# Rows and records padded to whole multiples of 64 bytes in a routed mixture-of-experts kernel

## The chip, the cores and the metric

The kernel runs on one core of one Trainium2 chip. The metric is the device time of one execution, in microseconds. Traces are of one profiled execution; the engines are called TensorE (PE in rows, PEld its weight loads), VectorE (DVE), ScalarE (ACT), GpSimd (POOL) and SyncE (SP, which only issues DMAs here).

## The reference

x is 16 batches of 512 tokens with 128 features. A small modulation network gives six vectors per batch (shift, scale and gate for each of two layers); the gates are kept away from zero. Everything is float32.

```python
mod = (silu(c) @ wmod).reshape(16, 6, 1, -1)
sa, ca, ga, sb, cb, gb = ...            # ga, gb: sign kept, magnitude at least 0.25
h = layernorm(x) * (1 + ca) + sa
x = x + ga * attn(h)                    # a decayed linear memory with 2 heads of 64, plus h itself
h = layernorm(x) * (1 + cb) + sb
x = x + gb * ffn(h)

def ffn(x):                             # 8 experts, hidden size 256, the best 2 for each token
    topk_logits, topk_idx = top_k(x @ router_w.T, 2)
    probs = softmax(topk_logits)
    hmid = gelu(x @ w1[e].T + b1[e])    # exact gelu
    y = hmid @ w2[e].T + b2[e]
    return sum of y * probs over the token's two experts
```

## The kernel before

There are two stages. **The batches** (loop over s, 17 steps): each of the 16 batches of 512 tokens goes through the first layer, the second layernorm and the router in a software pipeline written out by hand; a batch's parts run in steps s to s + 4. A token is named by its pair of experts, of which there are 28. What the second layer needs of a token is gathered in one row of `rows`: h2 (128 numbers), x1 (128), the gate (128), the two mixing weights PA and PB, the token's number TOKEN and one number more that is not used, ROW = 388 numbers or 1552 bytes in all. `rows` is a ring of RR = 5 batches; eight router logits stand ahead of each row in it. GpSimd scatters the rows to the DRAM tensor `region` by indirect DMAs (L1321, four of 128 rows per batch, in `scatter`), so that the tokens of one expert pair lie together. Before that, SyncE loads the gates into the ring (`load_gates`, L346), which waits until the ring's slot has been scattered five batches earlier; so does VectorE's residual (L934). At the start SyncE writes 128 rows of `blank` ahead of each pair's part (L352), which name no token.

**The blocks** (91 of them, 128 rows each): SyncE loads a block's rows from `region` into `blk` (L412, a ring of 20) and the two experts' halves of the record into `rec` (L402, a ring of 12). A half record holds, for one partition, an expert's first-layer weights (256 numbers) and its two biases, SIDE = 258 numbers or 1032 bytes; `w1b` holds the same in SBUF and is stored to the DRAM tensor `records` once (L355). Blocks 0 to 11 come from the first ten batches and start before the last batches are scattered. Blocks 12 to 39 hold the end of each pair's part, one pair each, and take their weights from `w1b`; before their first load SyncE waits for all scatters. Per block TensorE turns the rows (L630, `turn_block`, three blocks ahead), makes the first layer (L643, four products with the weights in `rec` or `w1b`) and the second (L655); ScalarE copies the turned rows (L796) and applies the gelu (L869); VectorE mixes, GpSimd multiplies by the gate (L1399) and scatters the result to the output (L1408).

The order of the work on every engine is written out by hand, and semaphores tie the engines together. SyncE's DMAs all use queue 1, GpSimd's use queue 0. The lines that the change touches fix the layout:

```python
H2, X1, GATE, PA, PB, TOKEN, ROW = 0, P, 2 * P, 3 * P, 3 * P + 1, 3 * P + 2, 3 * P + 4
SIDE = F + HALVES                       # F = 256, HALVES = 2
RECORD = 2 * SIDE
region = nc.dram_tensor("region", [DUMP + P, ROW], F32, kind="Internal").ap()
records = nc.dram_tensor("records", [E, P, SIDE], F32, kind="Internal").ap()
sp.dma_start(blk[:, j % BR, :], region[bass.ds(at[k], P), :])
region, bass.IndirectOffsetOnAxis(slots[:, n % RR, i:i + 1], 0), row(n)[:, i, :], None)
```

Of the kernel before, what the change touches and what calls it, by code (L numbers as in the profile page):

```python
# [12 lines left out]
P = 128  # L13
# [4 lines left out]
HALVES = 2  # L18
# [8 lines left out]
def adaln_retention_moe(nc, x, w_write, w_read, decay, log_alpha, router_w, w1, b1, w2, b2, c, wmod, out):  # L27
# [3 lines left out]
    E, F = b1.shape  # L31
# [22 lines left out]
    NOWHERE = 65535  # L54


    H2, X1, GATE, PA, PB, TOKEN, ROW = 0, P, 2 * P, 3 * P, 3 * P + 1, 3 * P + 2, 3 * P + 4


    SIDE = F + HALVES  # L60
    RECORD = 2 * SIDE

    region = nc.dram_tensor("region", [DUMP + P, ROW], F32, kind="Internal").ap()
    records = nc.dram_tensor("records", [E, P, SIDE], F32, kind="Internal").ap()
    gates_dram = nc.dram_tensor("gate_rows_dram", [NG, B, P], F32, kind="Internal").ap()

    with ExitStack() as ctx:
        def sb(name, shape, dt=F32):
            return ctx.enter_context(nc.sbuf_tensor(name, shape, dt))
# [51 lines left out]
        w2_raw = sb("w2_raw", [P, E, F])  # L121
        w1b = sb("w1b", [P, E, SIDE])
        w2t = sb("w2t", [P, E, HALVES, P])
# [18 lines left out]
        rows = sb("rows", [P, RR, NC, E + ROW])  # L142
# [164 lines left out]
        def load(engine, ap, most):  # L307
            _, values = nc.values_load_multi_w_load_instructions(
                ap, engines=(engine,), min_val=0, max_val=most,
                skip_runtime_bounds_check_because="the table holds sums of counts that are clipped to this range")  # L310
            return values
# [19 lines left out]
        def column(j):  # L331
            return j // 2 * SIDE + j % 2 * P

        def bias(j):
            return j // 2 * SIDE + F + j % 2

        with nc.Block() as block:
            @block.sync
            def _(sp):
# [54 lines left out]
                def load_records(i):  # L394
                    n = min(4, BLOCKS - i)
                    sides = [load(ENGINE.SP, entries(i, 2 + side, n), E - 1) for side in range(2)]
                    for k in range(n):
# [3 lines left out]
                        for side in range(2):  # L401
                            sp.dma_start(rec[:, m % CR, side * SIDE:(side + 1) * SIDE],  # L402
                                         records[bass.ds(sides[side][k], 1), :, :].rearrange("a p r -> p (a r)")
# [484 lines left out]
            def _(dve):  # L888
# [264 lines left out]

                for s in range(B + 1):
                    a, b, _, e = (three(s - k) for k in range(4))
                    if s + 1 < B:
                        statistics_x(s + 1)
# [145 lines left out]
            def _(pool):  # L1303
# [50 lines left out]
                                        pattern=[[1, P]], channel_multiplier=-1)  # L1354
                nc.gpsimd.memset(ones16[:], 1.0)
                nc.gpsimd.memset(hot[:], 0.0)
                nc.gpsimd.memset(blank[:], 0.0)
                nc.gpsimd.memset(rows[:, :, :, E + ROW - 1:E + ROW], 0.0)
                nc.gpsimd.memset(steps_of[:, 0, :], 1.0)
                nc.gpsimd.memset(steps_of[:, 2, :], 0.0)  # L1360
                nc.gpsimd.memset(steps_of[:, 3, :], 1.0)
# [86 lines left out]
```

## Time and profile before

| | |
|---|---|
| three runs | 374.33, 370.76, 374.39 us; median 374.33 |
| profiled execution | 373.72 us; its span 371.9 us |
| TensorE busy | 340.6 us (92%) |
| VectorE, ScalarE, GpSimd busy | 284.7, 265.3, 250.5 us |
| queue 1 (SyncE) | 50.35 MB; queue 0 (GpSimd) 17.84 MB |
| mean granted TensorE clock | 0.96 of full |

The span is the time from the first to the last instruction of the profiled execution. A busy share is an average over both stages, so the windows have to be read by stage. A DMA share is the mean share of time in which the core's 16 DMA engines had packets under way; it can pass 1 since packets overlap.

### The profile page before, as it was taken

What the parts mean: (1) busy time and instruction counts of PE and PEld (TensorE: products, weight loads), DVE (VectorE), ACT (ScalarE), POOL (GpSimd) and SP (SyncE); (2) the same over time, 40 slices, a digit from 0 to 9 for tenths busy, and PEclk for the clock granted to TensorE, in tenths of its full rate; (3) what the DMA queues carried; (4) which work ended last, traced back from release to release, by engine and by line L of the source; (5) the groups of instructions that cost most, each with busy time, mean ns of one, the idle gap of its engine ahead of it and who ended that gap; (6) DMA issues with size and microseconds to landing.
All of it is one profiled execution on the core that took longest, in us unless ns stands there. A gap on an engine that the chain in (4) does not pass through costs nothing.

```text
span 371.9 us, 11565 instructions
## 1 busy us (share of the span) xinstructions
PE 340.6 (92%) x3214; PEld 322.1 (87%) x3214; DVE 284.7 (77%) x1352; ACT 265.3 (71%) x834; POOL 250.5 (67%) x364
## 2 busy tenths in 40 slices
PE   6798999989999999996799999999999999999940
PEld 5697898968899888885799999999999999999940
DVE  5456788887888889997479997887877887798860
ACT  7767888878888888866576666667776666667720
POOL 6512257775777777756742776888848888888860
PEclk9589999999999999999699999999999999999995
DMA  6454684586687455536996753589989998998100
GB/s 173 111 174 137 151 144 136 170 210 186 155 129 137 129 159 152 117 120 146 379 369 182 228 151 107 167 242 286 286 245 261 283 282 262 280 277 236 50 2 0
DMA packets 62718, 68.93 MB, mean 185 GB/s; under 512 B 7576, under 2 KB 58080, under 8 KB 62656
## 3 DMA queue, kind: packets, MB, share of 16 engines
q1 hardware_dynamic: 55648, 50.35, 52.4%
q0 software_dynamic: 7008, 17.84, 13.3%
q8 instruction: 28, 0.46, 0.5%
q14 instruction: 34, 0.28, 0.2%
HBM read 46.28 MB, written 22.73 MB: 186 GB/s over the span
## 4 chain that ended last, share of the span: by engine, by line
PE 69%; DVE 10%; issue 6%; POOL 5%; ACT 3%; DMA 2%; SPq 1%; POOLq 0%; DVEq 0%; ACTq 0%
PE bank L643 22%; PE bank L655 21%; PE bank L463 3%; PE bank L630 3%; PE bank L548 3%; PE bank L478 3%; PE bank L443 3%; PE bank L513 3%; POOL region L1321 2%; PE bank L522 2%; PE bank L523 2%; DVE stats L895 2%; PE bank L507 2%; DMA rec<-records 2%; POOL rstd L1310 2%
## 5 line engine op out<-in xcount | busy, mean ns | idle before, releaser
L1408 POOL DMA_INDIRECT out<-o_b,blk x91 | 91.9, 1010 | 27.1 <-issue 21.8
L655 PE MATMUL bank<-w2t,g 128*128 (+1 forms) x728 | 96.2, 275 | 0.2 <-DVE y_b L1227 0.2
L655 PEld LDWEIGHTS bank<-w2t,g 128*128 128x128 f32 x728 | 88.5, 192 | 0.6 <-issue 0.6
L1321 POOL DMA_INDIRECT region<-rows,slots x64 | 69.1, 1080 | 20.0 <-issue 16.0
L869 ACT ACTIVATE g<-bank,rec 128x128 f32<-128x128 f32 x252 | 71.5, 374 | 3.9 <-PE bank L643 2.3
L643 PE MATMUL bank<-ht,rec 128*128 128x128 f32 x504 | 68.3, 280 | 1.3 <-DMA rec<-records 1.0
L643 PEld LDWEIGHTS bank<-ht,rec 128*128 128x128 f32 x504 | 62.7, 196 | 1.8 <-ACT ht L796 1.4
L796 ACT ACTIVATE ht<-bank 128x128 f32<-128x128 f32 x91 | 25.1, 277 | 52.9 <-PE bank L630 52.3
L1222 DVE SCALAR_TENSOR_TENSOR y_b<-bank,blk,u_b 128x128 f32<-128x128 f32 x91 | 31.7, 348 | 17.9 <-DVE u_b L1211 15.3
L1399 POOL TENSOR_TENSOR f_b<-y_b,blk 128x128 f32<-128x128 f32 x80 | 37.6, 470 | 10.3 <-DVE y_b L1227 8.2
L1211 DVE TENSOR_SCALAR u_b<-b_rows,blk 128x128 f32 (+1 forms) x91 | 37.7, 414 | 7.7 <-issue 7.7
L1307 POOL TENSOR_SCALAR var_eps<-moments 128x4 f32<-128x4 f32 x32 | 7.6, 236 | 51.2 <-DVE moments L909 50.9
L1215 DVE SCALAR_TENSOR_TENSOR u_b<-b_rows,blk,u_b 128x128 f32<-128x128 f32 x91 | 35.2, 386 | 0.9 <-issue 0.2
L1310 POOL TENSOR_TENSOR rstd<-var_eps,minus_half 128x4 f32<-128x4 f32 x32 | 33.4, 1043 | 2.7
L869 ACT ACTIVATE g<-bank,w1b 128x128 f32<-128x128 f32 x112 | 31.8, 374 | 0.1
L1238 DVE TENSOR_TENSOR o_b<-f_b,blk 128x128 f32<-128x128 f32 x91 | 28.1, 310 | 4.2 <-POOL f_b L1399 4.2
L1227 DVE SCALAR_TENSOR_TENSOR y_b<-bank,blk,y_b 128x128 f32<-128x128 f32 x91 | 31.2, 342 | 0.0
L643 PE MATMUL bank<-ht,w1b 128*128 128x128 f32 x224 | 29.6, 275 | 0.0
L643 PEld LDWEIGHTS bank<-ht,w1b 128*128 128x128 f32 x224 | 27.2, 192 | 0.0
L694 ACT ACTIVATE xhat<-rows,shift,rstd 128x128 f32<-128x128 f32 x64 | 26.2, 482 | 1.0 <-DVE shift L915 1.0
L443 PE MATMUL bank<-ident,xhat 128*128 128x128 f32 x128 | 21.0, 289 | 6.2 <-ACT xhat L694 6.2
L694 ACT ACTIVATE xhat<-x_in,shift,rstd 128x128 f32<-128x128 f32 x64 | 26.1, 481 | 0.0
(180 smaller groups left out, 687.1 us busy)
## 6 DMA issues: line engine op xcount, KB each, us to landing
blk<-region SPq DMA_DIRECT2D x91, 194.0 KB, 3.4
rec<-records SPq DMA_DIRECT2D x126, 129.0 KB
x_in<-in_L_attn_out SPq DMA_DIRECT2D x16, 256.0 KB, 3.8
rows<-gate_rows_dram SPq DMA_DIRECT2D x16, 256.0 KB, 10.0
region<-blank SPq DMA_DIRECT2D x15, 194.0 KB
w_raw<-in_L_ffn_w SPq DMA_DIRECT2D x8, 256.0 KB, 4.5
out<-o_b,blk POOLq DMA_INDIRECT x91
records<-w1b SPq DMA_DIRECT2D x8, 129.0 KB, 12.4
```

The costliest lines, as they stand in the source:

```text
L443: last = turn(dst[:, i * P:(i + 1) * P], src[:, i * P:(i + 1) * P], ident[:])
L643: last = mm(bank[1 + i % 2][:, j * P:(j + 1) * P], w, ht[:, i % 2, :], start=True, stop=True)
L655: last = mm(bank[6 - 3 * (i % 2)][:, (j // 2) * P:(j // 2 + 1) * P], g[:, i % 2, j, :], w, start=(j % 2 == 0), stop=(j % 2 == 1))
L694: last = activation(xhat[:, which, i * P:(i + 1) * P], src(i), ACT.Identity, bias=shift[:, which, i:i + 1], scale=rstd[:, which, i:i + 1])
L869: activation(g[:, i % 2, j, :], bank[1 + i % 2][:, j * P:(j + 1) * P], ACT.Gelu, bias=b).then_inc(g_ready, 1)
L1211: ts(u_b[:, i % 2, :], of_pair(e), blk[:, i % BR, PA:PA + 1], None, ALU.mult).then_inc(u_ready, 1)
L1215: stt(out=u_b[:, i % 2, :], in0=of_pair(e), scalar=blk[:, i % BR, PB:PB + 1], in1=u_b[:, i % 2, :], op0=ALU.mult, op1=ALU.add).then_inc(u_ ...
L1222: stt(out=y_b[:, i % YR, :], in0=bank[6 - 3 * (i % 2)][:, 0:P], scalar=blk[:, i % BR, PA:PA + 1], in1=u_b[:, i % 2, :], op0=ALU.mult, op1= ...
L1310: nc.gpsimd.tensor_tensor(rstd[:, which, :], var_eps[:, which, :], minus_half[:], ALU.pow).then_inc(ln_rstd[which], 1)
L1321: nc.gpsimd.indirect_dma_start(region, bass.IndirectOffsetOnAxis(slots[:, n % RR, i:i + 1], 0), row(n)[:, i, :], None).then_inc(scattered[ ...
L1399: nc.gpsimd.tensor_tensor(f_b[:, i % YR, :], y_b[:, i % YR, :], blk[:, i % BR, GATE:GATE + P], ALU.mult).then_inc(f_gated, 1)
L1408: nc.gpsimd.indirect_dma_start(out_rows, bass.IndirectOffsetOnAxis(blk[:, i % BR, TOKEN:TOKEN + 1].bitcast(U32), 0), o_b[:, i % OR, :], No ...
```

## The change

A token row gets 400 numbers (1600 bytes) instead of 388 (1552), by ROW = 3 * P + 16, and a half record 272 (1088 bytes) instead of 258 (1032). The added numbers carry nothing. They travel with every blank store, scatter and block load, and with every record store and load. `rows`, `blk`, `rec`, `w1b` and `blank` grow in SBUF. GpSimd clears the added columns once: one memset more, for `w1b`, and a wider one for `rows`. No other instruction is added, taken out or moved. Lines of the changed kernel are numbered one higher than before, and from the new memset on two higher.

```diff
-    H2, X1, GATE, PA, PB, TOKEN, ROW = 0, P, 2 * P, 3 * P, 3 * P + 1, 3 * P + 2, 3 * P + 4
-    SIDE = F + HALVES
+    H2, X1, GATE, PA, PB, TOKEN, ROW = 0, P, 2 * P, 3 * P, 3 * P + 1, 3 * P + 2, 3 * P + 16
+    SIDE = F + 16
     RECORD = 2 * SIDE
...
                 nc.gpsimd.memset(hot[:], 0.0)
+                nc.gpsimd.memset(w1b[:, :, F + HALVES:], 0.0)
                 nc.gpsimd.memset(blank[:], 0.0)
-                nc.gpsimd.memset(rows[:, :, :, E + ROW - 1:E + ROW], 0.0)
+                nc.gpsimd.memset(rows[:, :, :, E + TOKEN + 1:E + ROW], 0.0)
```

## Rows read from the trace of the kernel before

**Rows 1.** The page: busy time and share of each engine; the chain that ended last.

```profile
PE 340.6 (92%) x3214; PEld 322.1 (87%) x3214; DVE 284.7 (77%) x1352; ACT 265.3 (71%) x834; POOL 250.5 (67%) x364
...
PE 69%; DVE 10%; issue 6%; POOL 5%; ACT 3%; DMA 2%; SPq 1%; POOLq 0%; DVEq 0%; ACTq 0%
```

**Rows 2.** Windows: length, busy PE, PEld, DVE, ACT, POOL, clock, DMA share, GB/s.

```profile
30.00:70.00 40.00, 39.34 (x418) 35.52 (x418) 30.66 (x178) 34.91 (x90) 20.01 (x28) 1.00 0.65 158
...
290.00:320.00 30.00, 30.00 (x270) 29.89 (x269) 23.34 (x78) 20.40 (x80) 26.41 (x36) 1.00 0.92 275
```

**Rows 3.** Waits of TensorE from 160 us on: total, times, longest.

```profile
PE bank L443 <- ACT xhat L694: 4.4, 1, 4.4
PE bank L643 <- DMA rec<-records: 1.0, 1, 1.0
```

**Rows 4.** Timeline: start, duration; last scatter of batch 9, gate load, residual.

```profile
148.37 1.10 POOL L1321 DMA_INDIRECT region<-rows,slots  x1 [0.20 <-issue]
...
157.02 0.36 SPq L346 DMA_DIRECT2D rows<-gate_rows_dram  x1
...
163.63 0.69 DVE L934 TENSOR_TENSOR rows<-x_in,bank 128x512 f32<-128x512 f32 x1
```

**Rows 5.** Chain of work, then timeline with idle time before, around the first record.

```profile
174.09 5.95 DMA rec<-records
...
185.78 0.89 PE bank L643 x8
...
177.78 0.63 PE L443 MATMUL bank<-ident,xhat 128*128 128x128 f32 x4 [4.35 <-ACT xhat L694]
...
179.12 0.43 ACT L796 ACTIVATE ht<-bank 128x128 f32<-128x128 f32 x2
...
180.17 2.04 PE L643 MATMUL bank<-ht,rec 128*128 128x128 f32 x8 [1.03 <-DMA rec<-records]
```

**Rows 6.** Timeline around block 12, and landing times of blk loads, 190 to 215 us.

```profile
194.86 1.06 POOL L1321 DMA_INDIRECT region<-rows,slots  x1 [0.30 <-issue]
...
200.58 11.91 SPq L412 DMA_DIRECT2D blk<-region  x13
...
201.28 0.27 PE L630 MATMUL bank<-ident,blk 128*128 128x128 f32 x1
...
203.17 0.31 PE L630 MATMUL bank<-ident,blk 128*128 128x128 f32 x1
...
DMA to landing us min/median/max: 2.5/3.3/3.3
```

**Rows 7.** DMA view from 174 to 198 us: all packets, then queue 0.

```profile
DMA packets 6270, 8.84 MB, mean 368 GB/s; under 512 B 848, under 2 KB 5485, under 8 KB 6267
...
q0 software_dynamic: 1044, 3.24, 34.6%
```

**Rows 8.** Windows of 2 us around the saturated stretch, columns as in rows 2.

```profile
180.00:182.00 2.00, 1.83 (x8) 1.86 (x9) 0.64 (x2) 0.00 (x0) 1.66 (x2) 0.50 1.08 380
...
186.00:188.00 2.00, 2.00 (x21) 2.00 (x20) 1.13 (x8) 1.41 (x7) 1.02 (x2) 1.00 1.05 372
...
198.00:200.00 2.00, 2.00 (x20) 2.00 (x20) 1.96 (x9) 1.41 (x7) 0.99 (x1) 1.00 0.24 77
```

**Rows 9.** Window of the first loads, columns as in rows 2.

```profile
4.00:6.00 2.00, 1.08 (x7) 0.79 (x6) 1.76 (x8) 1.79 (x5) 0.08 (x1) 1.00 0.97 306
```

**Rows 10.** Timeline of GpSimd at the start: two memsets, deviation of batch 1.

```profile
8.97 0.41 POOL L1357 MEMSET blank<- 128x388 f32 x1
9.33 0.12 POOL L1358 MEMSET rows<- 128x20 f32 x1
...
13.25 0.23 POOL L1307 TENSOR_SCALAR var_eps<-moments 128x4 f32<-128x4 f32 x1 [0.46 <-DVE moments L909]
```

**Rows 11.** Timeline: the last loads of token rows, the last turn.

```profile
342.22 1.37 SPq L412 DMA_DIRECT2D blk<-region  x3
...
351.69 0.27 PE L630 MATMUL bank<-ident,blk 128*128 128x128 f32 x1
```

## The prediction

> **What bounds the kernel now.** I read the page's busy shares and slices first, then the stages by windows, then the waits, and last the timeline around every place at which a DMA that the change touches could be late. TensorE is busy for 340.6 of 371.9 us [rows 1]; VectorE, ScalarE and GpSimd are below 77%. The windows show two stages [rows 2]. In the stage of the batches, here from 30 to 70 us, TensorE is busy for 98% of the stretch; in that of the blocks, here from 290 to 320, for all of it. The chain that ended last is TensorE's for 69% of the span, and DMA carries 2% of it [rows 1]. So the DMAs that the change makes longer or better placed are beside other work almost everywhere, and the question is at which single points TensorE waits for one of them.
>
> From 160 us on, TensorE's longest waits are 4.4 us for the last xhat (a chain through VectorE, GpSimd and ScalarE, no DMA) and 1.0 us for the first expert record [rows 3]; the view lists four more, of 0.5 us or less, none for a DMA. In the batch stage no engine waits for a scatter or a gate load by name. VectorE's residual (L934) must wait until the scatter of five batches earlier has landed, so I looked at how late that is: the last scatter of batch 9 is issued at 148.37 for 1.10 us, and the gate load that waits for it goes out at 157.02, 7.6 us after its end [rows 4]. The residual of batch 14, which needs batch 9's slots in the ring, runs around 163.6 us [rows 4]: 6.6 us of slack. A scatter that lands a microsecond later or earlier there moves nothing.
>
> Two points are left. **The first record:** the chain has the record's DMA from 174.09 for 5.95 us, and the first L643 starts at 180.17 after 1.03 us of waiting [rows 5]. The turned block it also needs is there about 179.4 (the copies of two blocks go from 179.12 to 179.55) [rows 5]. **The first tail block:** SyncE waits for all scatters, sends block 12's load at 200.58, and it lands 2.5 to 3.3 us later, thus at 203.1 or just after; TensorE's turn of that block (L630) is at 203.17, 1.89 us after the one before it, and takes 0.31 us where the one before took 0.27 [rows 6]. So I read this load as just in time: 0.04 us of stall, no slack.
>
> **The change, part by part.** On every engine the instructions keep their order; one memset is added, and the shapes of others grow.
>
> *Bytes.* A token row grows by 48 of 1552 bytes, 3.1%; half a record by 56 of 1032, 5.4%. Every load, store and scatter has 128 rows before and after; only their length changes. Where the DMA engines are not full, this is hidden. They are full from 174 to 198 us: 8.84 MB at 368 GB/s [rows 7]. Of this, queue 0 (the scatters) moves 3.24 MB [rows 7], which leaves 5.6 MB of loads. A block's load is 198.7 KB of rows (128 x 1552) and 264.2 KB of records (256 x 1032), so 57% of the 5.6 MB, 3.2 MB, are records. The extra is 3.24 x 0.031 + 3.2 x 0.054 + 2.4 x 0.031 = 0.35 MB, at 368 GB/s 0.95 us, if a byte of padding costs as much as any other.
>
> *At the first record* only what is moved between 174 and 180.04 counts: 6.0 us at 368 GB/s is 2.2 MB, of which 0.26 MB is the first pair of halves. Extra: 0.26 x 0.054 + 1.94 x 0.031 = 0.074 MB, or 0.2 us, all of it on the path. Everything behind it (routing of the last batch, its scatter, the blocks) moves along.
>
> *At the first tail block* at most the rest of the 0.95 us, 0.75 us, is added to the landing of the last scatter, and the stall there would show every bit of it. But the rate had fallen to 77 GB/s from 198 us on [rows 8], two microseconds before SyncE went on at 200.58: the last scatter, issued at 194.86 [rows 6], lands after the queue has emptied. So the lower bound is 0. I take a bit under half, 0.3 us, since the last scatter still shares the engines with the end of the backlog.
>
> *Alignment.* The other end of the cost: rows that start and end on 64 bytes may be written and read faster per byte. No row of this trace has such a pair to compare. The nearest are the x and wmod loads at the start, whose rows are whole multiples of 64 bytes, 306 GB/s at a share of 0.97 [rows 9], and the saturated stretch with rows of 1552 and 1032 bytes at 368: nothing in them says that misaligned rows are slow. If they are, the gain is capped: at the first record TensorE can start at 179.4 instead of 180.17, 0.8 us, and at block 12 there is 0.04 us to gain. I take no gain.
>
> The Trainium skill (DMA: Bandwidth & Descriptors, How a descriptor splits into AXI transactions) has a descriptor begin at the 256-byte boundary below its start and go in 32-byte beats. Averaged over all row starts, an estimate from that rule gives 52.5 beats for 1552 bytes and 53.0 for 1600, 36.5 for 1032 and 37.0 for 1088: 1.0 and 1.4% more, not 3.1 and 5.4. By it the 0.95 us would be 0.3, and the sum about +0.2 us instead of +0.5. No row shows beats; the trace neither agrees nor disagrees.
>
> *GpSimd at the start.* The added memset of w1b is 8 x 14 elements, that of rows grows from 20 to 260, blank from 388 to 400. Memsets of 20 and of 388 elements last 0.12 and 0.41 us [rows 10], some 0.8 ns an element: 0.19 us for the new one, +0.19 and +0.01 for the others, 0.4 us in all at most. Behind them on GpSimd stand the mask's triangle and the deviation of batch 1, before which GpSimd idles for 0.46 us waiting for VectorE [rows 10]: this covers it. Without that cover it would cost up to 0.4 us once.
>
> *The block stage.* the last three loads of token rows are issued from 342.22 on within 1.37 us, and the last turn is at 351.69 [rows 11]; with 3.3 us to land [rows 6] that is 4.8 us of slack. One block needs 198.7 and 264.2 KB in 1.89 us, 245 GB/s, and 256 after the change; the stretch from 174 to 198 delivered 368. Cost nothing.
>
> **Sum** against the profiled execution: 0.2 + 0.3 + 0 = +0.5 us on 373.72 us (its span 371.9 and 1.8 us around it) is 374.2 us. The median of the three runs shown is 374.33, so this profile stands for it within 0.2%. The three runs spread over 3.6 us, and about 1% is what a measurement of this kernel can tell from no change.
>
> **The rivals.**
> (a) *Padding is free or aligned rows are cheaper.* The record writes, the scatters and both loads get faster. The first record comes up to 0.8 us sooner; the rest was hidden anyway: 372.9 to 373.7 us. For it: before the change a pitch of 1552 bytes puts every other row 16 bytes off a 32-byte boundary, and a scatter takes 7.6 us to land after its issue has ended [rows 4]. Against: the first record waits for a queue that moves 368 GB/s. The Trainium skill (Collectives: The Full Stack, Rules for kernel authors) says of collectives' buffers that 32-byte alignment prevents a hardware read-modify-write; if it holds for these scatters, this is the case that comes true. No row shows a read-modify-write.
> (b) *The clock.* TensorE idles for 4.35 us before 177.78 [rows 5], and the granted clock stands at 0.50 from 180 us (the lower level, 1.2 GHz) and is back at 1.00 at 186 [rows 8]. From 180.17 to 185.78 TensorE does three groups of eight passes (L643, L548, L643), for 5.6 us; one L643 group takes 0.89 us from 185.78 on [rows 5], so at the full clock three and the small turn between them would take about 3. A run in which the clock does not fall there would be 2.6 us shorter, and one of the three runs is at 370.76. If the median run after the change is such a one, 371 to 371.8 us. The change does nothing for or against it: the idle time before it is no DMA's.
> (c) *Slower: the first tail block.* If the rows of 1600 and 1088 bytes cost clearly more per packet, the saturated stretch grows, the last scatter lands later, SyncE sends block 12 later, and TensorE stands still for all of it. From 0.04 us on it shows; for 1% (3.7 us) the 24 us would have to grow by 15%. The nearest row for such a price: from 290 to 320 us the DMA engines are at a share of 0.92 with 275 GB/s, against 1.05 with 372 at 186 us [rows 2, 8], so a byte there holds an engine 1.19 times as long. At that factor 24 us become 28.5: 378 us. Against it: that later stretch isn't short of bandwidth, and a longer packet is normally no dearer per byte.
> (d) *The change doesn't do what it says*: the tensors in DRAM might not begin on 64 bytes, and every row would then straddle as before. Then only the bytes remain: 374.2, and 374.7 with the upper end at the tail block.
>
> **How the numbers follow.** The forecast with (d), 373.7 to 375.3 us: 0.60. (a): 0.16. (b), alone or with (a): 0.16. (c), over 1%: 0.06. A remaining 0.02 for something in the batch stage that I see no sign of. The range takes in the forecast with both ends of its costs (+0.2 + 0.75 on 374.39, the longest run: 375.3, and a little more), (a) and (b) down to 370.5: 0.9 of the chance by these cases, less what I may have missed. Faster by over 1% needs (b) with a gain beside it: 0.11. Slower by over 1%: 0.08. Within 1%: 0.81.
>
> **What the profile after would show.** Right: TensorE's busy time and the 1.90 us per block unchanged; the wait for the first record between 0.3 and 1.5 us; the turn of block 12 1.9 to 2.7 us after that of block 11; the same number of packets with more bytes; GpSimd's idle time before batch 1's deviation smaller than 0.46 us. Wrong: a batch period that differs from before by more than 0.1 us, or a record or row load that TensorE waits for in the block stage; a scatter that lands much sooner would show (a) at work even with the time unchanged. The prediction fails if a wait for landing that my reading calls slack was in truth the last to end, for the profile names only one releaser of each wait.

## The result, and the profile after

After the change the kernel takes 370.74 us (median of 20 runs, 369.23 to 372.24), the kernel before in the same comparison 373.05 us (median of 20, 370.01 to 380.8). The ratio is 0.9954, with a 95% interval from 0.9932 to 0.9977: 0.46% or 1.7 us faster (0.9 to 2.5 us by the interval; the two medians by themselves lie 2.3 us apart). That is within 1%, but clearly not nothing. Three runs of the kernel before, of 375.64 us and more, count as a slower state of the chip; without them its slowest run is 374.87 us, so the upper end falls by 2.6 us and the lower by 0.8 us.

The profiled run of the new kernel takes 371.44 us, its span 369.7 us, 2.2 us less than the span of 371.9 before. The page after, busy times and queues (packets, MB, share of the 16 engines' span):

```profile
PE 340.6 (92%) x3214; PEld 322.0 (87%) x3214; DVE 284.1 (77%) x1352; ACT 265.7 (72%) x834; POOL 251.4 (68%) x365
...
DMA packets 62718, 70.93 MB, mean 192 GB/s; under 512 B 7576, under 2 KB 58080, under 8 KB 62656
...
q1 hardware_dynamic: 55648, 51.96, 51.0%
q0 software_dynamic: 7008, 18.24, 13.1%
```

TensorE is as busy as before, 340.6 us [rows 1]; what went is idle time. The same two lines of the kernel before:

```profile
q1 hardware_dynamic: 55648, 50.35, 52.4%
q0 software_dynamic: 7008, 17.84, 13.3%
```

The packets are as many on both queues, the bytes are 2.0 MB more, and the share of time that they hold the engines is smaller: 52.4% of a span of 371.9 is 194.9 us, 51.0% of 369.7 is 188.5. So 3% more bytes took 3% less of the engines' time.

**Where the 2.2 us came from.** Start to start of the values (L463, L464 after), the steps of the batches keep the same length in both traces but for one. Step 7 lasts 11.80 us before (71.02 to 82.82) and 9.79 after (71.11 to 80.90), 2.01 us less. From the values of batch 1 to those of batch 15 it is 137.10 us before and 135.23 after, 1.87 us less in all. The rest is 0.4 us less up to the turn of block 13, and 0.1 us more or less at either end. (The first step is left out, here and in all comparisons below: it takes 8.95 us in six of the 13 profiles of this document and 9.9 to 10.5 in the other seven, padded or not. Between 16 and 21 us the granted clock is 0.50, the lower level, in the profiles of before and after, whose first steps take 10.35 and 10.32 us, and 1.00 in that of before_again below, whose first step takes 8.95.)

The timeline of TensorE in step 7, before (start and duration in us, then idle time before it and what ended it):

```profile
71.02 1.16 PE L463 MATMUL bank<-wwt,h_t 128*128 128x128 f32 x8
...
79.78 0.65 PE L513 MATMUL bank<-kept,z 128*64 128x128 f32 x6
82.07 0.81 PE L513 MATMUL bank<-kept,z 128*64 128x128 f32 x10 [1.64 <-issue]
82.82 1.16 PE L463 MATMUL bank<-wwt,h_t 128*128 128x128 f32 x8
```

and after:

```profile
71.11 1.16 PE L464 MATMUL bank<-wwt,h_t 128*128 128x128 f32 x8
...
79.88 1.09 PE L514 MATMUL bank<-kept,z 128*64 128x128 f32 x16
80.90 1.16 PE L464 MATMUL bank<-wwt,h_t 128*128 128x128 f32 x8
```

L513 is the group of eight products of a batch's reads, each of two passes, so 16 passes. The kernel waits for the operands ahead of the group and for nothing inside it, yet TensorE stops after the sixth pass for 1.64 us, and the profile shows nothing that it waits for ("issue"). Windows of 2 us around it, before (length, busy PE, PEld, DVE, ACT, POOL, clock, DMA share, GB/s):

```profile
76.00:78.00 2.00, 1.92 (x26) 1.59 (x26) 1.95 (x8) 1.17 (x3) 1.79 (x3) 1.00 1.07 323
78.00:80.00 2.00, 2.00 (x21) 1.88 (x21) 1.93 (x13) 1.83 (x5) 1.30 (x2) 1.00 1.00 233
80.00:82.00 2.00, 0.43 (x6) 0.19 (x3) 1.91 (x24) 1.53 (x4) 1.19 (x2) 1.00 1.00 227
```

and after:

```profile
76.00:78.00 2.00, 1.92 (x26) 1.58 (x27) 1.93 (x9) 1.28 (x3) 1.88 (x3) 1.00 1.02 335
78.00:80.00 2.00, 2.00 (x20) 1.88 (x20) 1.93 (x12) 1.74 (x5) 1.32 (x3) 1.00 0.73 195
80.00:82.00 2.00, 2.00 (x25) 1.83 (x26) 1.93 (x25) 2.00 (x6) 1.07 (x2) 1.00 0.39 64
```

The last two columns are what to see. Before, the DMA engines are full until 82 us, while what they move falls from 323 to 227 GB/s: they are held longer per byte. After, they are free again within 78 to 80 us. In this stretch SyncE issues the second four of the record stores, here before the change:

```profile
76.39 4.53 SPq L355 DMA_DIRECT2D records<-w1b  x4
```

**The other places that the prediction named.** The waits of TensorE from 160 us on, after (total, times, longest):

```profile
PE bank L444 <- ACT xhat L695: 4.5, 1, 4.5
...
PE bank L644 <- ACT ht L797: 0.2, 1, 0.2
```

The 1.0 us for the first record [rows 3] is not there in this run. The first tail block (L631), with the turn before it and the one behind:

```profile
198.72 0.27 PE L631 MATMUL bank<-ident,blk 128*128 128x128 f32 x1
...
200.92 0.33 PE L631 MATMUL bank<-ident,blk 128*128 128x128 f32 x1
...
202.88 0.27 PE L631 MATMUL bank<-ident,blk 128*128 128x128 f32 x1
```

It comes 2.20 us after the turn before it, against 1.89 before [rows 6], so this stall grew by 0.31 us in this profile. GpSimd at the start, the added memset and the idle time ahead of batch 1's deviation:

```profile
9.19 0.18 POOL L1358 MEMSET w1b<- 128x112 f32 x1
...
9.70 0.32 POOL L1360 MEMSET rows<- 128x260 f32 x1
...
13.83 0.23 POOL L1308 TENSOR_SCALAR var_eps<-moments 128x4 f32<-128x4 f32 x1 [0.44 <-DVE moments L910]
```

And a stretch of the block stage, columns as above, in which TensorE never stops, as before [rows 2]:

```profile
290.00:320.00 30.00, 30.00 (x270) 29.90 (x269) 23.46 (x81) 20.51 (x79) 26.28 (x35) 1.00 0.91 277
```

### The profile page after: what moved, and what is told of

Read it like the earlier page. It is cut to its first block, busy times and chain, and to the rows that moved or that the text cites. A ratio compares the mean times of both kernels' runs of the same rounds, so it can differ in the third digit from the quotient of the medians.

```text
span 369.7 us, 11566 instructions
## 1 busy us (share of the span) xinstructions
PE 340.6 (92%) x3214; PEld 322.0 (87%) x3214; DVE 284.1 (77%) x1352; ACT 265.7 (72%) x834; POOL 251.4 (68%) x365
## 4 chain that ended last, share of the span: by engine, by line
PE 67%; DVE 10%; issue 6%; POOL 6%; ACT 4%; DMA 3%; POOLq 0%; SPq 0%; DVEq 0%; ACTq 0%
PE bank L644 21%; PE bank L656 20%; POOL region L1322 3%; PE bank L464 3%; PE bank L444 3%; PE bank L514 3%; PE bank L549 3%; PE bank L479 3%; PE bank L523 3%; PE bank L631 3%; PE bank L524 2%; DVE stats L896 2%; PE bank L508 2%; POOL rstd L1311 2%; ACT h L742 2%
## 5 line engine op out<-in xcount | busy, mean ns | idle before, releaser
L644 PE MATMUL bank<-ht,rec 128*128 128x128 f32 x504 | 67.7, 278 | 0.4 <-issue 0.2
L644 PEld LDWEIGHTS bank<-ht,rec 128*128 128x128 f32 x504 | 62.1, 194 | 1.0 <-ACT ht L797 0.6
L1216 DVE SCALAR_TENSOR_TENSOR u_b<-b_rows,blk,u_b 128x128 f32<-128x128 f32 x91 | 34.4, 378 | 0.9 <-issue 0.2
L644 PE MATMUL bank<-ht,w1b 128*128 128x128 f32 x224 | 29.6, 275 | 0.0
L644 PEld LDWEIGHTS bank<-ht,w1b 128*128 128x128 f32 x224 | 27.2, 192 | 0.0
```

The source lines that it names most:

```text
L644: last = mm(bank[1 + i % 2][:, j * P:(j + 1) * P], w, ht[:, i % 2, :], start=True, stop=True)
L1216: stt(out=u_b[:, i % 2, :], in0=of_pair(e), scalar=blk[:, i % BR, PB:PB + 1], in1=u_b[:, i % 2, :], op0=ALU.mult, op1=ALU.add).then_inc(u_ ...
```

## The experiments

There are three questions. Does the gain repeat, and which half of the change carries it? Is it the alignment or something that the edit brings along? Is TensorE's stop in step 7 the place? "Stop" below is always the excess of step 7, start to start of the values, over 9.79 us, in the one profiled run of a kernel; it comes from the trace, the ratio from the timed runs. There are 12 timed runs of each kernel and 29 to 35 of the kernel before beside them.

### The change again, its halves, and as many bytes without alignment

**both_again** is the changed kernel once more.

> The changed kernel once more, beside the kernel before. Three theories. Stores: the record stores with rows of 1032 bytes at 8-byte offsets hold the DMA engines full from 76 to 82 us, and TensorE, which stops for 1.64 us inside one group of L513 products there, waits for something that comes through these engines; aligned stores end sooner. Record: the first expert record lands sooner. Chance: the difference of the first comparison (ratio 0.9954) is run-to-run spread. Stores and record expect a ratio of 0.993 to 0.997 again and no stop inside L514 near 80 us; chance expects 1.000 +- 0.002.

Measured: 370.76 us, ratio 0.9956 (0.9930 to 0.9982). The profile has no stop, and 135.19 us from the values of batch 1 to those of 15. The gain repeats.

**records_only** pads the records alone:

```diff
-    SIDE = F + HALVES
+    SIDE = F + 16
```

> Half records of 1088 bytes, token rows of 1552 as before. Stores: all of the gain is here, no stop of over 1 us inside L514 near 80 us, ratio 0.995. Record: about half of the gain of the first record, ratio 0.998. Chance: 1.000.

Measured: 370.54 us, ratio 0.9972 (0.9942 to 1.0003). **rows_only** pads the token rows alone:

```diff
-    H2, X1, GATE, PA, PB, TOKEN, ROW = 0, P, 2 * P, 3 * P, 3 * P + 1, 3 * P + 2, 3 * P + 4
+    H2, X1, GATE, PA, PB, TOKEN, ROW = 0, P, 2 * P, 3 * P, 3 * P + 1, 3 * P + 2, 3 * P + 16
```

> Token rows of 1600 bytes, half records of 1032 as before. Stores: the stop of 1.6 to 1.9 us inside L514 near 80 us is still there, ratio 0.999 to 1.000. Record: the token rows ahead of the first record get through sooner, its wait falls from 1.03 us to under 0.5, ratio 0.998. Chance: 1.000.

(The clearing of the added columns goes with each half.) Measured: 370.43 us, ratio 0.9956 (0.9925 to 0.9987), where the expectation by the stores alone was no gain. The same group of products in the two traces, with the records alone padded:

```profile
78.42 0.65 PE L514 MATMUL bank<-kept,z 128*64 128x128 f32 x6
...
79.62 0.82 PE L514 MATMUL bank<-kept,z 128*64 128x128 f32 x10 [0.54 <-issue]
```

and with the rows alone:

```profile
78.40 1.55 PE L514 MATMUL bank<-kept,z 128*64 128x128 f32 x16
```

The stop is at the same place in both and shorter than before: step 7 is 0.91 us and 0.45 us over its length (in the second the group lasts 1.55 us where it takes 1.09). The intervals of the two halves overlap with each other and with the whole, so their shares can't be told apart by the times. The rows alone are clear of no change; the records alone only nearly so (the interval ends at 1.0003).

**same_bytes_misaligned** pads by more than the change does, but to lengths that are not multiples of 32 bytes: rows of 1616 bytes, records of 1096.

```diff
-    H2, X1, GATE, PA, PB, TOKEN, ROW = 0, P, 2 * P, 3 * P, 3 * P + 1, 3 * P + 2, 3 * P + 4
+    H2, X1, GATE, PA, PB, TOKEN, ROW = 0, P, 2 * P, 3 * P, 3 * P + 1, 3 * P + 2, 3 * P + 20
...
-    SIDE = F + HALVES
+    SIDE = F + 18
```

> Token rows of 1616 bytes and half records of 1096: as long as in the change or a little longer, but each row starts at multiples of 16 and 8 bytes as before. If alignment does it (stores and record), the gain is gone: ratio 1.000 to 1.003, the stop near 80 us back. If the padding itself does it (other addresses in SBUF, other lengths), the ratio is 0.995 as with the change.

Measured: 371.19 us, ratio 1.0001 (0.9972 to 1.0030). By the ratio no gain is left. The distance to the change is smaller than that sounds: the intervals of this kernel and of both_again (0.9930 to 0.9982), run beside it, just overlap, and its median is 0.4 us above that of both_again and 0.75 below the 371.94 of the kernel before. In the trace the stop is back, 1.46 us in all:

```profile
79.40 0.65 PE L514 MATMUL bank<-kept,z 128*64 128x128 f32 x6
...
81.14 0.82 PE L514 MATMUL bank<-kept,z 128*64 128x128 f32 x10 [1.09 <-issue]
```

This kernel has the added memset, the later addresses and more padding than the change; only the row lengths' divisibility is missing. So the better part of the gain comes from the alignment, and the bytes by themselves cost nothing that the times show.

**multiple_of_32** has rows of 1568 bytes (3 * P + 8) and records of 1056 (F + 8), multiples of 32 and not of 64, in the same two lines.

> Rows of 1568 and half records of 1056 bytes, multiples of 32 and not of 64. If whole 32 bytes are what counts, as good as the change, 0.995 to 0.997, and the stop is under 0.3 us; if it takes 64, no gain: 0.999 to 1.001 and a stop of 1 us or more.

Measured: 370.73 us against 371.55, ratio 0.9960 (0.9926 to 0.9995), stop 0.10 us. As good as the change, with half of its padding or less: 32 bytes are enough.

### Is it the stop in step 7?

**before_again** is the kernel before, unchanged.

> The kernel before against itself: ratio 1.000, and a second trace of it. The stop inside the L513 group near 80 us, after its sixth product, is there again, of 1 to 2 us. Whether TensorE waits for the first record again tells if that wait of 1.03 us was typical; if it is gone here, the change did not remove it.

Measured: 372.26 us, ratio 1.0010 (0.9975 to 1.0045). Its profiled run has no stop in step 7, but one of 0.45 us two steps later; from the values of batch 1 to those of 15 it takes 135.65 us. One profile of the kernel before is thus not like another: the stop differs from run to run. Nor do whole profiled times compare: this one took 369.21 us, less than the 371.44 of the changed kernel, 1.4 us of it by its short first step. The four kernels with rows off 32 bytes and the stores in their place (before, before_again, before_two_more, same_bytes_misaligned) take 137.10, 135.65, 136.98 and 136.59 us for these steps, 136.6 on average; the three padded ones (after, both_again, multiple_of_32) 135.23, 135.19 and 135.18. That is 1.4 us, of the size of the 1.7 us that the ratio gives. It also fits with the wide spread of the kernel before: a loss that comes in some runs and not in others raises the upper end most.

**before_two_more** is the kernel before with two more warm-up products at the very start, to see if the stop hangs on the pass that is due or on how many instructions came before it. The two products are four passes and four weight loads.

```diff
-                keep_busy(8)
+                keep_busy(10)
```

> Two more warm-up products at the start of TensorE's program, each of four instructions (two weight loads, two passes); nothing waits for them. If the stop near 80 us is a wait for the next piece of TensorE's program, it keeps its place in the instruction stream and comes four passes earlier in the group: after the second product of L513, not after the sixth. If it is a wait for data of the batch, it stays after the sixth. Time: 1.000 either way.

Measured: 371.79 us, ratio 1.0011 (0.9974 to 1.0048). The stop has moved:

```profile
78.41 0.43 PE L513 MATMUL bank<-kept,z 128*64 128x128 f32 x2
...
80.24 1.03 PE L513 MATMUL bank<-kept,z 128*64 128x128 f32 x14 [1.39 <-issue]
```

It comes after the second pass, not the sixth, with the data, the addresses and the transfers as they were. Every other trace here that shows the group in two pieces, whatever its store order or row lengths, has the break after the sixth. So the place goes by the count of TensorE's instructions, which points to instructions as what the engine lacks. The DMA view of the kernel before, from 76 to 80 us, shows two queues named "instruction" on the same engines (packets, MB, share):

```profile
q1 hardware_dynamic: 679, 0.55, 50.7%
q0 software_dynamic: 164, 0.53, 49.2%
q8 instruction: 1, 0.02, 2.0%
q14 instruction: 2, 0.02, 1.6%
```

The start and duration of these packets in the traces tie one of them to the stop. Queue 8 carries 28 packets of 16384 bytes in each of the 13 traces, one for every 251 to 256 of TensorE's instructions on average, as TensorE's program would. The one due in step 7 ends at 80.53 us in the trace of before, and the seventh pass starts at 82.07, 1.54 us later. In the other five traces with a stop of 0.9 us or more in that step, the pass behind the break starts 1.33 to 1.80 us after the end of that packet. In none of the 13 does the seventh pass (the third in before_two_more) start sooner than 1.18 us after it. In four of the traces without a stop (after, both_again, before_late_stores, after_double_stores) the packet had ended 2.1 to 3.5 us before the pass ran. In the six traces with the longer stops the packet starts 7.3 to 8.3 us after the start of step 7, in these four 4.6 to 5.9 us after.

So I read the stop as the next piece of TensorE's program arriving late. That the packet is late and the pass follows it is in every trace; that stores and scatters on full engines are what delays it is argued from the DMA shares, for no run delays that packet by itself.

**before_spread_stores** leaves the rows as they were and issues one record store in each of steps 6 to 13, where the kernel has four in each of 6 and 7.

```diff
-                    if 6 <= n < 8:
-                        for e in range(4 * n - 24, 4 * n - 20):
-                            store_record(e)
+                    if 6 <= n < 14:
+                        store_record(n - 6)
```

> The kernel before, rows unpadded, with its eight record stores issued one per step over eight steps and not four and four. Stores theory: the DMA engines are no longer full at 80 us, the stop inside L513 is under 0.3 us, and the ratio is 0.995 to 0.997, as good as the change. If the length of the stop hangs on the scatters' alignment alone, it stays over 1 us and the ratio at 1.000.

Measured: 371.11 us, ratio 0.9975 (0.9942 to 1.0008), stop 0.91 us, with the DMA engines at a share of 0.72 in that window:

```profile
78.00:80.00 2.00, 1.46 (x19) 1.09 (x18) 1.99 (x22) 2.00 (x5) 0.60 (x3) 1.00 0.72 215
```

Shorter than the 2.01 us before and not gone: the record stores aren't the only traffic that the stop needs. The times do not tell this kernel from the kernel before or from the padded ones.

**before_late_stores** sends all eight stores four steps later (the wait at n == 10, and `if 10 <= n < 12` with `range(4 * n - 40, 4 * n - 36)`).

> The kernel before with its record stores four steps later (near 105 and 115 us), four and four as before. Stores theory: no stop at the sixth product of L513 near 80 us; ratio 0.995 to 0.998, unless another piece of TensorE's program is due just then, in which case a stop shows up near 105 or 115 us and the ratio is 1.000.

Measured: 371.60 us, ratio 0.9983 (0.9948 to 1.0018). In its trace the stop is gone, and the steps take 135.20 us, as in the padded kernels; the times don't tell it from the kernel before. Its first record comes late:

```profile
179.95 2.05 PE L643 MATMUL bank<-ht,rec 128*128 128x128 f32 x8 [2.43 <-DMA rec<-records]
```

This wait was 1.03 us in the profile of before, 2.43 here, 0.87 with the stores spread, 0.54 in after_double_stores, and in all other profiles no DMA ended a wait there, before_again and same_bytes_misaligned, with rows off 32 bytes, among them. One profile of each can't say if the late stores lengthened it. They do say that the wait can be absent without the change.

**before_double_stores** and **after_double_stores** store each record a second time, to a tensor that nothing reads, in the kernel before and in the changed one:

```diff
                 def store_record(e):
                     sp.dma_start(records[e, :, :], w1b[:, e, :]).then_inc(records_stored, 16)
+                    sp.dma_start(copies[e, :, :], w1b[:, e, :]).then_inc(copies_stored, 16)
```

> The kernel before with every record store issued twice (the second copy goes to a tensor that nobody reads). Stores theory: the DMA engines stay full for longer after 76 us, and the stop inside L513 at its sixth product grows to 3 us or more; ratio 1.005 to 1.012. If the stop has nothing to do with the load on the DMA engines, it stays between 0 and 2 us and the ratio is 1.000 to 1.002.

> The changed kernel with every record store issued twice. If whole 64-byte rows drain faster, the stop is at least 1 us shorter than in the same edit of the kernel before, and the ratio is 0.997 to 1.002; if alignment does nothing for the stores, the stop and the ratio are those of the other.

Measured: 372.10 us, ratio 1.0007 (0.9967 to 1.0046), without the padding, and 370.67 us, ratio 0.9962 (0.9927 to 0.9998), with it. The window in which the stop falls, without padding:

```profile
80.00:82.00 2.00, 0.91 (x11) 0.54 (x11) 1.97 (x24) 1.92 (x5) 0.81 (x2) 1.00 0.93 277
```

and with it:

```profile
80.00:82.00 2.00, 2.00 (x20) 1.97 (x19) 1.39 (x9) 1.95 (x6) 1.80 (x2) 1.00 0.51 120
```

With padding, twice the stores bring no stop, and the engines are at 0.51 again. Without it the trace has 1.46 us of stop in step 7, where 3 us or more were expected, and 0.53 in step 6, and VectorE waits once for an x load that is late:

```profile
104.02 0.87 DVE L899 BATCH_NORM_STATS2 stats<-x_in 128x6 f32<-128x128 f32 x4 [2.68 <-DMA x_in<-in_L_attn_out]
```

Its steps take 140.35 us, the longest of all; yet its median is only 0.2 us above that of the kernel before beside it (371.89). This one profile shows damage, the timed runs don't show any clear of noise (0.5 to 1.2% were expected), so doubling the stores does not scale the loss as a simple count of store time would.

### The disputed cost by itself

**row_lengths_alone** computes nothing of the layer. It was run once. It has phases one after the other, each 24 transfers of 128 rows, from or to SBUF, sent by SyncE and ScalarE in turn: stores and loads with rows of 1032, 1056, 1088 and 1096 bytes, then 1552 and 1600, and at last scatters of GpSimd.

> Not the layer: 24 transfers of 128 rows each, one kind after the other with nothing beside them, and zeros as output. Stores of 1032, 1056, 1088 and 1096 bytes, loads of the same, stores and loads of 1552 and 1600, scatters of 1552, 1600 and 1616. If misaligned rows are dear to write, the stores of 1032 and 1096 take at least 1.3 times as long as those of 1056 and 1088, and the loads differ by under 5%; if a byte costs the same everywhere, all times go by the length alone (1.00, 1.02, 1.05, 1.06).

The windows of the phases (length, busy DVE and POOL, clock, DMA share, GB/s); the first four are stores of 1032, 1056, 1088 and 1096 bytes, the next four loads of the same:

```profile
9.11:24.58 15.47, 0.29 (x1) 0.00 (x0) 1.00 0.88 205
24.58:35.81 11.23, 0.00 (x0) 0.00 (x0) 1.00 0.88 289
35.81:47.03 11.22, 0.00 (x0) 0.00 (x0) 1.00 0.88 298
47.03:62.19 15.16, 0.00 (x0) 0.00 (x0) 1.00 0.89 222
62.19:73.84 11.65, 0.00 (x0) 0.00 (x0) 1.00 0.86 272
73.84:85.59 11.75, 0.00 (x0) 0.00 (x0) 1.00 0.86 277
85.59:97.09 11.50, 0.00 (x0) 0.00 (x0) 1.00 0.87 291
97.09:109.32 12.23, 0.00 (x0) 0.00 (x0) 1.00 0.85 275
109.32:124.76 15.44, 0.00 (x0) 0.00 (x0) 1.00 0.88 309
124.76:139.60 14.84, 0.00 (x0) 0.00 (x0) 1.00 0.91 331
```

The stores of 1032-byte rows take 15.47/11.22 = 1.38 times as long as those of 1088, with 5% fewer bytes; the two multiples of 32 are equal, and 1096 is nearly as slow as 1032. A packet is one row here, and lasts 69 ns on average for 1032 bytes and 51 for 1088. Loads differ by 6% at most. The last two rows are stores of 1552 and 1600 bytes: 4%. So 1552, a multiple of 16, costs far less than 1032 and 1096, which are multiples of 8 only. The row length sets where rows start in SBUF as well as in DRAM; the runs don't tell these two apart, and only the stores are hurt. Scatters of 1552, 1600 and 1616 bytes go at one pace, 20 in 25 us, but here GpSimd's issuing is the limit (DMA share 0.42 to 0.44), so this does not price them where the engines are full; the first of the three:

```profile
175.00:200.00 25.00, 0.00 (x0) 19.11 (x20) 1.00 0.42 159
```

## Why the prediction was right, and where it was wrong

The range and the most likely class came true, but 370.74 us is only 0.24 us above the lower end of the range, and the reason has no place in the sum. That is luck: the sum had the sign wrong.

**The step that failed** is the reading of the batch stage: "In the batch stage no engine waits for a scatter or a gate load by name", and from it "A scatter that lands a microsecond later or earlier there moves nothing." I measured the slack of one data dependency, the ring of slots, and took it for the whole. TensorE doesn't wait there for a transfer of data; it stops in the middle of a group with "issue" behind it, 1.64 us in the profile of before, while the DMA engines are full. My views of waits began at 160 us [rows 3], and my window of the batch stage, 30 to 70 us [rows 2], ended just ahead of it. The prediction's own sign of being wrong, a batch period that differs by more than 0.1 us, is there: 11.80 us against 9.79 in step 7. A list of waits over the whole span would have had it as its second line:

```profile
PE bank L443 <- ACT xhat L694: 6.2, 2, 4.4
PE bank L513 <- issue: 1.6, 1, 1.6
```

**"I take no gain"** from alignment fell with it. The price per row was wrong: "nothing in them says that misaligned rows are slow" was true of the rows I quoted, but these were loads, and a stretch of loads and scatters together, and loads of 1032 bytes cost only 1.01 times those of 1088. Stores of 1032 bytes cost 1.38 times those of 1088. The cap of 0.8 us was a cap at one place only. Rival (a) had the cause right (aligned writes are cheaper) and the place wrong; at the first record it promised up to 0.8 us, and the measured 1.7 us came from elsewhere. The Trainium skill (Collectives: The Full Stack, Rules for kernel authors), cited there for its rule of 32 bytes, says it of collectives' buffers; row_lengths_alone fits it for plain stores, with 11.23 us at 1056 bytes against 15.47 at 1032, but has only 4% at 1552, which is off 32 too. No run shows a read-modify-write. By the beat count that I took from the Trainium skill (DMA: Bandwidth & Descriptors, How a descriptor splits into AXI transactions), 36.5 beats against 37.0 as an estimate, 1032 bytes would be slightly cheaper than 1088; for stores the measurement decides against it.

**Bytes at the first record**, +0.2 us: not seen; the profile after has no such wait, where 0.3 to 1.5 us were named as the sign of being right. The wait varies from none to 2.43 us among profiles regardless of padding, so a term of 0.2 there could not be confirmed, nor did it matter. Treating the 1.03 us of one profile as fixed was wrong.

**The first tail block**, +0.3 us: met in number, but not shown as a cost of bytes. After the change the turn comes 2.20 us behind the one before it, in both_again 2.16, against 1.89 before. But it is 1.90 in after_double_stores, which has the same row lengths, and 1.90 in same_bytes_misaligned, whose rows are longer. The 7.6 us that rival (a) takes for the landing of a scatter is the time until SyncE's next load, so only an upper bound: behind the last scatter, for which SyncE does wait, it is 4.7 us [rows 6].

**GpSimd's memsets**, nothing: right. The new one takes 0.18 us where 0.19 was estimated, that of rows 0.32, and the idle time that covers them went from 0.46 to 0.44 us. **The block stage**, nothing: right; from the turn of block 13 to the end of the span all three profiles of before, after and both_again have 166.8 us.

**Clock (b) and (c), (d).** The clock drops in the new kernel too (eight L644 passes take 2.08 us from 178.27 on, and 1.06 from 198.83), so (b) isn't what brought 370.74. A tail slower by 1% through dearer packets (c) is excluded: the turn of block 12 grew by 0.31 us at most. And same_bytes_misaligned against the change shows that the padding does align the rows, so not (d).

**The size.** 374.2 was forecast and 370.74 measured. Of the 3.5 us, 0.7 are the reference: the sum starts from the profiled 373.72 us, and the median of 20 runs of the kernel before is 373.05. Another 0.5 are the forecast cost. The remaining 2.3 are the difference of the medians, of which the ratio supports 1.7.

**What stays open.** First, why the rows alone do as much as both. Stores of 1552 bytes are only 4% dearer by themselves, and scatters weren't run by themselves in full engines. The packets of the traces give a hint. From 70 to 86 us the scatter's packets of three rows last 246 to 275 ns on average in the five traces with rows and records off 32 bytes and four or more record stores per step. With either half padded they last 207 and 208 ns, with both 200 to 206. With both unpadded and the stores spread or moved away they last 194 and 197. So the two kinds of misaligned writes seem to hurt each other, and padding either relieves both. Second, whether the stop accounts for all of the 1.7 us. The profiles' steps give 1.4, but moving the stores away, which clears the stop in the trace, brought 0.9983 (0.9948 to 1.0018), in which both no gain and that of the change would fit. Third, whether the start of a row in DRAM or in SBUF is what counts. No kernel tried here is clearly faster than the changed one; multiple_of_32 equals it with less memory.

## What to carry to other kernels

Give rows that are written to DRAM, by store or scatter, a length that is a multiple of 32 bytes: here it cost 1 to 5% more bytes, and the DMA engines were free sooner. Before calling a stage free of DMA waits, list its waits over the full span and look for "issue" in the middle of a group whose operands are long ready, and at the DMA share of that moment: with the engines full, TensorE stood still here with no dependency to name, most likely for want of instructions. A gain of half a per cent whose cause comes and goes from run to run needs several profiles of the kernel before; one alone would have put 2.0 us on step 7, where a second one had no stop.

## What the runs showed of the hardware that I had not expected

Stores and loads of the same rows differ: 24 transfers of 1032-byte rows take 15.47 us as stores and 11.65 as loads, those of 1088 bytes 11.22 and 11.50. The slower store shows no higher DMA share (0.88 in both), only fewer bytes per second. And two warm-up products at the start of a program move a stop some 70 us later by four passes: where TensorE stops depends on how many instructions lie ahead, so an edit far away might move such a stop onto or off a busy stretch of the DMA engines; no run here shows that.
